# Token-tile column blocks of 152, 512 and 512 in place of 408, 384 and 384

**Profiler page.** One profiled execution on the slowest core, in us unless ns is written; L12 is line 12 of the kernel. 1 busy time (PEld: TensorE's weight loads), 2 busy tenths in 40 slices (PEclk: granted clock), 3 DMA queues, 4 the chain that ended last, 5 costly groups with the idle time before them and its releaser, 6 DMA issues.

```text
span 371.6 us, 5757 instructions
## 1 busy us (share of the span) xinstructions
PE 362.7 (98%) x2030; PEld 360.9 (97%) x2030; DVE 164.9 (44%) x474; ACT 67.6 (18%) x151; POOL 18.4 (5%) x37
## 2 busy tenths in 40 slices
PE   5899999999999999999999999999999999999996
PEld 5899999999999999999999999999999999999996
DVE  2996955234514243343433533444335343453333
ACT  3755122212222201021011010210101101101010
POOL 1001050000040000000000000000000000000000
PEclk9999999999999999999999999999999999999999
DMA  7761341041103060423413324144042242331311
GB/s 219 249 215 56 92 134 61 0 169 56 41 16 115 0 196 14 174 81 108 169 58 135 105 88 169 56 137 148 21 183 82 98 169 80 113 134 59 115 56 56
DMA packets 15773, 39.31 MB, mean 106 GB/s; under 512 B 2067, under 2 KB 7315, under 8 KB 15764
## 3 DMA queue, kind: packets, MB, share of 16 engines
q1 hardware_dynamic: 15764, 39.20, 30.7%
HBM read 29.39 MB, written 10.10 MB: 106 GB/s over the span
## 4 chain that ended last, share of the span: by engine, by line
PE 96%; DMA 2%; SPq 1%; DVE 1%; ACT 0%; issue 0%
PE ps L652 56%; PE ps L613 25%; PE ps L602 6%; PE ps L674 6%; PE ps L668 2%; DMA wf_raw<-wf 2%; PE ps L692 0%; SPq L205 0%; DVE o_sb L570 0%; PE ps L629 0%; PE ps L683 0%; SPq L200 0%; DVE wf_hl L188 0%; DVE wc_hl L188 0%; ACT wc_hl L185 0%
## 5 line engine op out<-in xcount | busy, mean ns | idle before, releaser
L652 PE MATMUL ps<-g,x 128*128 128x384 f32 (+1 forms) x1152 | 219.7, 343 | 0.0
L652 PEld LDWEIGHTS ps<-g,x 128*128 128x128 f32 x1152 | 204.6, 188 | 1.1
L613 PE MATMUL ps<-wf_hl,wc_hl 128*128 128x388 f32 (+1 forms) x504 | 94.2, 348 | 0.0
L613 PEld LDWEIGHTS ps<-wf_hl,wc_hl 128*128 128x128 f32 x504 | 94.0, 210 | 0.0
L188 DVE TENSOR_TENSOR lw_hl<-ps,lw_hl 128x128 fp32r<-128x128 f32 x16 | 4.7, 292 | 65.8 <-ACT lw_hl L185 65.8
L602 PE MATMUL ps<-wf_hl,wc_hl 128*128 128x388 f32 (+1 forms) x144 | 27.5, 354 | 5.8 <-ACT wf_hl L185 4.4
L602 PEld LDWEIGHTS ps<-wf_hl,wc_hl 128*128 128x128 f32 x144 | 26.9, 199 | 6.1 <-ACT wf_hl L185 4.4
L441 DVE SCALAR_TENSOR_TENSOR bsum<-wf_hl,bc,bsum 128x388 f32<-128x388 f32 (+1 forms) x48 | 27.7, 623 | 1.0 <-DVE bsum L441 0.9
L188 DVE TENSOR_TENSOR g<-ps,g 128x388 f32 (+3 forms) x24 | 12.8, 555 | 32.1 <-ACT g L185 32.1
L570 DVE TENSOR_TENSOR o_sb<-ps,o_sb 128x384 f32<-128x384 f32 (+1 forms) x48 | 24.1, 513 | 2.2 <-PE ps L674 1.0
L674 PE MATMUL ps<-wc_hl,lw_hl 128*128 128x384 f32 (+1 forms) x144 | 25.0, 318 | 0.0
(11 more groups left out here) (50 smaller groups left out, 132.6 us busy)
## 6 DMA issues: line engine op xcount, KB each, us to landing
x_raw<-xT SPq DMA_DIRECT2D x16, 512.0 KB, 4.2
o_sb<-xr SPq DMA_DIRECT2D x16, 512.0 KB, 3.3
out<-o_sb SPq DMA_DIRECT2D x14, 512.0 KB, 2.7
wf_raw<-wf SPq DMA_DIRECT2D x7, 580.0 KB, 5.4
wc_raw<-wc SPq DMA_DIRECT2D x6, 512.0 KB, 3.3
c_st<-p_dram SPq DMA_DIRECT2D x21, 72.5 KB, 2.2
p_dram<-p_hl SPq DMA_DIRECT2D x2, 580.0 KB, 4.4
wf_raw<-wc SPq DMA_DIRECT2D x8, 128.0 KB, 3.9
```

What stands on the lines that cost most here:

```text
L613: ins = pe.matmul(out_block(odd, b), stationary(a, k), wf_moving[b][:, m, k, :], start=(k == 0 and n == 0), stop=(k == KT - 1 and n == 2))
L652: ins = pe.matmul(sums(h, b), x[h][:, a, k, :], g[:, m, k, lo:hi], start=(k == 0 and n == 0), stop=False, skip_group_check=True)
```

**Starting point.**

| what | value |
|---|---|
| median of three runs | 373.27 us (lowest 373.07) |
| span of the profiled execution | 371.6 us |
| PE busy (x2030) | 362.7 us, 98% |
| PE weight loads busy (x2030) | 360.9 us, 97% |
| VectorE, ScalarE, GpSimd busy | 164.9, 67.6, 18.4 us |
| granted TensorE clock, mean | 1.000 |
| PE on the chain that ended last | 96% |
| of this, block matmuls of the token tiles (L652) | 56% |
| of this, row tiles of the first stage (L613) | 25% |

**Task.**

```python
# x: (8, 256, 1024) float32; itok: one adapter of 8 for each of the 8 batches
low  = x @ A_cond[itok].T                                  # rank 16, per batch
cond = x @ W_cond.T + b_cond + scale[itok] * low @ B_cond[itok].T
gate_logits = cond @ gate_w.T                              # 8 experts
weights, selected = top_k(gate_logits, 2); weights = softmax(weights)
result = cond @ base_w.T + base_b
result += 2.0 * sum over e of w_full[e] * (cond @ lora_A[e].T) @ lora_B[e].T   # rank 16 each
return x + result
```

**Patch.** The blocks are cut at 152 and 664 columns in place of 408 and 792. Block 0 then has no output columns. Expert products, additions to the residual, the releases of banks and the last stores go over blocks 1 and 2 alone, and block 0 waits for no release but one ahead of the first tile.

```diff
--- before.py
+++ after.py
@@ -36,8 +36,7 @@
 EARLY = 2
 
 
-OUT0 = 256
-TBLOCKS = [(0, GW - D + OUT0), (GW - D + OUT0, GW - (D - OUT0) // 2), (GW - (D - OUT0) // 2, GW)]
+TBLOCKS = [(0, GW - D), (GW - D, GW - D // 2), (GW - D // 2, GW)]
 LORA = slice(R, R + ER)
 GATE = slice(R + ER, R + EG)
 
@@ -48,6 +47,8 @@
 STACK = ONE_ROWS[-1] + 1
 T_BANK, W_BANK = 6, 7
 STAGE_A = NB * MT
+OUT_BLOCKS = range(1, NB)
+NO = len(OUT_BLOCKS)
 ROUTE_STEPS = 13
 
 
@@ -176,10 +177,10 @@
         def out_cols(b):
 
             lo, hi = TBLOCKS[b]
-            return slice(max(lo - R - EG, 0), hi - R - EG)
+            return slice(lo - R - EG, hi - R - EG)
 
         def out_sums(h, b):
-            return sums(h, b)[:, R + EG if b == 0 else 0:]
+            return sums(h, b)
 
         def split_high(act, out, raw):
             return act.activation(out, raw, ACT.Copy)
@@ -264,7 +265,7 @@
                     if h == TPB - 1:
                         sp.wait_ge(s_cfree, b + 1)
                         load_c(lambda part: p_dram[part][bass.ds((b + 1) * R, R), :])
-                    sp.wait_ge(s_free, STAGE_A + NB * t + NB)
+                    sp.wait_ge(s_free, STAGE_A + NO * t + NO)
                     sp.dma_start(out[bass.ds(t, 1)].rearrange("t p w -> (t p) w"), o_sb[:, h, :]).then_inc(s_store[h], 16)
                     sp.wait_ge(s_store[h], 16 * b + 16)
                     load_residual(t + 2, h)
@@ -273,12 +274,12 @@
             with sp.Fori(0, B - 1) as b:
                 batch(b)
             for t in range(TILES - TPB, TILES):
-                for n in range(NB):
-                    sp.wait_ge(s_free, STAGE_A + NB * t + n + 1)
+                for n in OUT_BLOCKS:
+                    sp.wait_ge(s_free, STAGE_A + NO * t + n)
                     cols = out_cols(n)
                     sp.dma_start(out[t, :, cols], o_sb[:, t % 2, cols]).then_inc(s_store[t % 2], 16)
             for h in range(2):
-                sp.wait_ge(s_store[h], 16 * (B - 1 + NB))
+                sp.wait_ge(s_store[h], 16 * (B - 1 + NO))
 
 
         @block.gpsimd
@@ -564,8 +565,8 @@
                 if not (last_batch and h == TPB - 1):
                     token_stack_low(t + 1, 1 - h)
                 dve.wait_ge(s_o[h], 16 * b + 16)
-                for n in range(NB):
-                    dve.wait_ge(s_out, NB * t + n + 1)
+                for n in OUT_BLOCKS:
+                    dve.wait_ge(s_out, NO * t + n)
                     slot = o_sb[:, h, out_cols(n)]
                     dve.tensor_tensor(slot, out_sums(h, n), slot, ALU.add).then_inc(s_free, 1)
 
@@ -646,7 +647,8 @@
 
 
                 lo, hi = TBLOCKS[b]
-                pe.wait_ge(s_free, STAGE_A + NB * (t - 2) + b + 1)
+                if b:
+                    pe.wait_ge(s_free, STAGE_A + NO * (t - 2) + b)
                 for k in range(KT):
                     for n, (a, m) in enumerate(PASSES):
                         ins = pe.matmul(sums(h, b), x[h][:, a, k, :], g[:, m, k, lo:hi], start=(k == 0 and n == 0),
@@ -700,9 +702,10 @@
                 if not last:
                     first_block(t + 1, 1 - h, b + (h == TPB - 1), between=[(1, transpose_weighted)])
                 pe.wait_ge(s_lwl, t + 1)
-                for n in range(NB):
+                for n in OUT_BLOCKS:
                     expert_products(h, n)
 
+            pe.wait_ge(s_free, STAGE_A - 2 * NB + 1)
             first_block(0, 0, 0)
             pe.wait_ge(s_blo, NB)
             pe.wait_ge(s_clo, MT - 1)
```

**Predicted.** TensorE was taken to bound the token tiles: blocks 1 and 2 +2.56 us, stack products +0.04, block 0 -1.87, expert products 1.39 to 1.37; net 0.71 a tile, 11.4 over 16: 384.7 us. Predicted 384.5, range 376 to 393.

**Effect.** Slower: a run takes 4.1% more time than it did.

The kernel after took 388.47 us against 373.17 us for the kernel before: a ratio of 1.0414, 95% interval 1.0401 to 1.0427, or 15.3 us slower. One of the four runs of the kernel before took 1258.13 us against 372.72 to 373.27 us for the others; the ratio leaves it out and is therefore a little above the quotient of the two medians. The profiled execution took 388.22 us, with a span of 386.4 us.

The account below looks back on a forecast made before the run.

Parts of the forecast that it names:

- TensorE bounds the token tiles: Token tiles: TensorE is busy 98% of the span, its matmuls follow without a gap, so the start-to-start distance counts.
- A short matmul does not hide the load of the next weights: Block 0: each 152-column matmul waits for its new 128x128 weights, 107 ns not 78; 1.87 us a tile saved.
- two lone 128-column matmuls: Kernel before: stretches around them leave 95 and 140 ns where columns make 68, read as weight loads no longer hidden.
- A floor of 95 ns: Block 0: a lower least distance between short matmuls than the 107 ns taken; the time would be 380 us.
- The strongest way to no loss: Block 0: a run of 152-column matmuls goes at 78 ns, gives back 2.57 us; about 372.6 us; no separate chance given.
- Wide blocks cost their columns plus 15 ns: Blocks 1 and 2: 512 columns take 228 ns; 48 x 53 ns = 2.56 us more a tile.
- six expert products of 512 columns: Expert products of a tile, after three of nine are dropped: from 1.39 to 1.37 us.
- Nothing else waits: Block 0: weighted products' low half ends 0.90 us after the transpose starts; eighteen matmuls of 107 ns cover that.
- The larger final addition and store: End of the kernel: they cost some tenths of a microsecond.

**Why the prediction was right, and which term was too small.**

The main cause of the 15.3 us: the output columns moved from block 0 into blocks 1 and 2 cost 2.78 us a tile there, and block 0 gave back only 1.85 us, because its 24 matmuls of 152 columns start only every 114 ns. Each comes with a 128x128 weight load of its own, and that load paces them. With the weights of 23 of the 24 cut to 64 columns, and with them the rows of the sums, the kernel took 374.55 us in place of 388.47: 13.9 of the 15.3 us went.

**TensorE bounds the token tiles.** It held. TensorE was busy 98% of the span before and after, at full clock, and its only waits, 5.3 us after, lie in the first stage.

**A short matmul does not hide the load of the next weights; the floor was put at 107 ns.** The mechanism held. In the run of 24 the floor came out as 114 ns, or 112 away from the transpose inside the block, and block 0 gave back 1.85 us a tile where 1.87 was forecast. The load came with every matmul, but not with other weights each time: a third of the loads repeat the weights of the matmul before, at the same pace. The load also paces matmuls elsewhere: in the last row tile of the first stage, whose weights are every eighth column, a load lasts 340 ns in place of 188, and matmuls of the same 384 columns start every 242 ns in place of 177.

The size of the floor was in part luck. It had been read from two lone 128-column matmuls of the kernel before, put at 95 and 140 ns where columns alone would make 68, and 107 was chosen between them, not worked out. The 140 went by 185 ns for each 408-column matmul around it; at the 187 ns that they took, the same stretch leaves about 90. A floor of 95 ns would have given 380 us by the prediction's own scale.

The load showed its rate when it was made shorter: 188 ns for 128 columns, 135 ns for 64, so 0.83 ns a column and 106 ns for 128. By the page "TensorE: Matmul & The Clock Gate" of the Trainium skill, section "LDWEIGHTS (loading the stationary operand)", a load takes its columns divided by 1.2 GHz, an estimated 107 ns for 128; the trace agrees in the part that grows with the columns, 106 ns, but not for the loads of every eighth column, which last 340 ns.

**The strongest way to no loss, that the lone matmuls are dear for being lone.** It fell. A run of 24 paid the floor at nearly every start. Three more causes were ruled out: with 232 moving columns in block 0 the interval was 116 ns and the time 389.33 us, so it is not the moving columns; with the sums written to two areas by turns the time was 388.66 us, so it is not the accumulation; and with the weights halved the interval fell to 76 ns, so it is not a fixed least interval of a matmul. With 152 columns and 64-column weights the median distance was 71 ns, less than the 78 that the prediction gave to the columns alone.

**Wide blocks cost their columns plus 15 ns, 228 ns at 512.** This is the term that was mis-sized. The 15 ns had been taken as fixed, from the 384-column pace of 175 ns. A 512 took 231 to 234 ns in the stretches of 24 (5.54 and 5.61 us). With blocks of 280, 448 and 448 columns the 448 took 204 ns. From 384 to 448 to 512 a column costs about 0.45 ns, not 0.417, so the extra time grows with the width. Blocks 1 and 2 with their stack products grew by 2.78 us a tile where 2.60 was forecast. The rest of the miss is smaller: block 0 gave back 1.85 in place of 1.87 us, and the six expert products of 512 columns took 1.43 where 1.37 was forecast, some 40 ns of it, it seems, the end of the last short matmul ahead of them. The whole is 0.95 us a tile in place of 0.71: 15.2 us in place of 11.4, and 388.5 in place of the 384.7 us of the sum. Why a column costs 0.45 ns at full clock was not tested. By the section "Back-to-back issue gap" of the same page of the Trainium skill the isolated warm gap is the columns divided by 2.4 GHz plus 2.5 ns, 216 ns at 512, and a sustained stream of loads and matmuls takes about 131 ns at 512; the trace differs from both, with 231 to 234, and the measurement decides.

**Nothing else waits.** It held. The low half of the weighted products ended 0.93 us after the transpose started, 1.17 us before TensorE came to the expert products that read it. The larger final addition and store were put at some tenths of a microsecond: from the first start of the last expert products to the end of the span it was 4.8 us after and 4.6 before.

That the loss comes from falling below the floor, and not from moving columns as such, shows when half of them are moved: with blocks of 280, 448 and 448 columns the kernel took 375.39 us, 1.007 of before (1.0052 to 1.0088). There block 0 ran at 133 ns, above the floor, and only the three expert products of 128 columns fell on it, at 113 ns each.

**What to carry to other kernels.**

When every matmul has a weight load of its own, its price is the larger of its columns and its load, so cut the columns into blocks that all lie above the load. Here the load reaches to somewhere between 232 moving columns (still 112 ns) and 256 (117 ns) for float32r weights of 128 columns. One cut that gathers the narrow leftovers in a block of their own saves a few instructions and pays the floor for each matmul in it. A lone short matmul between long ones already shows that there is a floor: subtract its neighbours' pace from the stretch around it. It gives the size only roughly, as an error of 2 ns in the pace of 24 neighbours moves it by 48.

Two openings that the trace shows were not tried: to leave out the loads that repeat the weights already there, a third of those in the blocks, and to lay out the weights of the last row tile of the first stage as neighbours, where 72 matmuls take some 65 ns more than those of the tiles before.

**What the runs showed of the hardware.**

Distances from start to start of matmuls that each have a weight load, in float32r at a granted clock of 1.00. They are medians between neighbours of one kind in the token tiles of the five kernels:

| moving columns | weight columns | median, ns |
|---|---|---|
| 152 | 64 | 71 |
| 152 | 128 | 112 |
| 232 | 128 | 112 |
| 256 | 128 | 117 |
| 280 | 128 | 129 |
| 384 | 128 | 175 |
| 408 | 128 | 187 |
| 448 | 128 | 204 |
| 512 | 128 | 232 |

- With 128-column weights the distance is flat from 152 to 232 moving columns. The other rows of the table lie within 2 ns of 3 ns plus 0.447 ns a column, a fit to these rows. What the part above 0.417 ns is stays open.
- The duration of a weight load in the trace, 188 to 192 ns, is not its pace: in block 0 loads follow one another every 112 ns, as the part that grows with columns (106 ns of the 188) would have it.
- A load that repeats the weights of the load before costs as much as another: the distance is 111 to 112 ns in the mean either way.
- A load of 128 weight columns that takes every eighth column lasts 340 ns in place of 188, and 384 moving columns do not hide it: 242 ns from start to start in place of 177.
